# Tree feed-forward: path weights in three bf16 parts, node numbers carried with the sorted rows

**Profiler page.** How to read it: one execution, slowest core, us unless ns; L and a number is a source line. 1 busy time by engine, 2 the same in 40 slices (tenths; PEclk the granted TensorE clock), 3 DMA queues, 4 the chain that set the end, 5 groups by cost and what they waited for, 6 DMA issues and landing times. The chain is left out here.

```text
span 3872.1 us, 53285 instructions
## 1 busy us (share of the span) xinstructions
PE 3044.4 (79%) x16470; PEld 2310.0 (60%) x16471; DVE 1958.1 (51%) x7499; ACT 1448.5 (37%) x4400; POOL 2079.9 (54%) x2268
## 2 busy tenths in 40 slices
PE   8799568487799778878777877887787787778777
PEld 3343354256355567676676666666666676667666
DVE  6755413667133565455455455545455545554553
ACT  0266112110042344444444443444444444444443
POOL 0000111213100777777777777777777777777774
PEclk8999789669899889889899888988998988898899
DMA  4221025035523433333333333333333333333332
GB/s 146 97 87 44 19 92 173 25 90 171 194 78 104 131 104 106 105 106 105 106 106 105 106 106 105 106 107 106 106 106 105 105 107 107 106 105 105 106 106 73
DMA packets 198370, 403.39 MB, mean 104 GB/s; under 512 B 43707, under 2 KB 92867, under 8 KB 195524
## 3 DMA queue, kind: packets, MB, share of 16 engines
q0 software_dynamic: 103424, 279.19, 25.0%
q1 hardware_dynamic: 73924, 111.32, 8.7%
q10 hardware_dynamic: 20736, 9.45, 0.9%
HBM read 392.84 MB, written 6.95 MB: 103 GB/s over the span
## 5 line engine op out<-in xcount | busy, mean ns | idle before, releaser
L1750 POOL DMA_INDIRECT table_rows<-in_tables,row_i x2048 | 1945.9, 950 | 674.1 <-issue 619.2
L2131 PE MATMUL psum<-pick_diag,table_rows 128*128 128x128 f32 x4096 | 833.3, 287 | 53.9 <-DMA table_rows<-in_tables,row_i 53.7
L2133 PE MATMUL psum<-table_rows,pick_diag 128*128 128x128 f32 x4096 | 824.5, 284 | 0.0
L2131 PEld LDWEIGHTS psum<-pick_diag,table_rows 128*128 128x128 f32 x4096 | 660.2, 203 | 61.9 <-DMA table_rows<-in_tables,row_i 61.8
L2133 PEld LDWEIGHTS psum<-table_rows,pick_diag 128*128 128x128 f32 x4096 | 655.9, 202 | 0.0
L2202 ACT ACTIVATE pick_diag<-ident,w 128x128 f32<-128x128 f32 x2064 | 630.2, 390 | 0.7 <-PEq L1851 0.7
L2154 PE MATMUL psum<-ring,kv 128*128 128x128 f32 x2238 | 434.2, 375 | 220.5 <-ACT ring L2211 220.5
L2154 PEld LDWEIGHTS psum<-ring,kv 128*128 128x128 f32 x2238 | 403.8, 280 | 253.9 <-ACT ring L2211 253.9
L2261 DVE TENSOR_TENSOR r<-r 128x1 f32<-128x1 f32 x123 | 19.7, 160 | 863.4 <-PE psum L2157 863.4
L2119 PE MATMUL psum<-kv,ring 128*128 128x512 f32 (+3 forms) x648 | 275.5, 557 | 81.7 <-ACT kv L2196 69.7
L2149 PE MATMUL psum<-ident,ring 128*128 128x128 f32 x1119 | 166.8, 286 | 155.7 <-ACT ring L2211 154.0
(11 more groups left out here) (524 smaller groups left out, 4555.0 us busy)
## 6 DMA issues: line engine op xcount, KB each, us to landing
ring<-in_adjT SPq DMA_DIRECT2D x80, 1024.0 KB, 5.2
table_rows<-in_tables,row_i POOLq DMA_INDIRECT x2048, 2.8
ring<-in_fff_w ACTq DMA_DIRECT2D x144, 64.0 KB, 2.2
ring<-in_fff_w SPq DMA_DIRECT2D x144, 64.0 KB, 2.2
ring<-in_fff_w POOLq DMA_DIRECT2D x96, 64.0 KB, 2.7
ew<-in_moe_w SPq DMA_DIRECT2D x8, 514.0 KB, 3.9
l_ew<-in_l_ew SPq DMA_DIRECT2D x1, 1536.0 KB
h_scat<-zero SPq DMA_DIRECT2D x1, 1280.0 KB, 5.3
```

The source lines that it names most:

```text
L1750: pool.indirect_dma_start(rows[:, t % SLOTS, k, :], None, io["tables"], bass.IndirectOffsetOnAxis(ap=row_i[:, t % (2 * SLOTS), k:k + 1], a ...
L2131: pe.matmul(bank[4][:, 2 * KEYS:2 * KEYS + P], rows[:, slot, k, 0:P], diag[:, c % 2, k, :], start=(k == 0), stop=(k == TOP - 1))
L2133: ins = pe.matmul(bank[4][:, 2 * KEYS + P:2 * KEYS + 2 * P], diag[:, c % 2, k, :], rows[:, slot, k, P:2 * P], start=False, stop=(k == TOP ...
```

**Starting point.**

| | us |
|---|---|
| median of 3 runs (lowest, highest) | 3871.07 (3867.27, 3876.24) |
| the profiled execution, its own time | 3873.75 |
| span of the profile | 3872.1 |
| busy in the span: TensorE / VectorE / ScalarE / GpSimd | 3044.4 / 1958.1 / 1448.5 / 2079.9 |
| first scatter starts / last scatter starts | 725.55 / 746.38 |
| load of the sorted rows is issued / first matmul on them | 750.81 / 757.94 |
| last product `scaled` starts | 822.80 |
| node loop: first picked token / last | 831.01 / 959.9 |

**Computes.**

```python
flat_x = layernorm(x)                                  # 2048 x 128
current = jnp.zeros((T,), dtype=jnp.int32)
for _ in range(DEPTH + 1):                             # DEPTH 7: 8 levels
    all_nodes.append(current)
    score = jnp.einsum('td,td->t', flat_x, w1s[current]) + b1s[current]
    all_logits.append(score)
    choice = ((jnp.sign(score) + 1.0) / 2.0).astype(jnp.int32)
    current = current * 2 + choice + 1
path_weights = jax.nn.gelu(jnp.abs(jnp.stack(all_logits, axis=1)), approximate=False)
for i in range(DEPTH + 1):
    t_i = jnp.einsum('td,tdo->to', flat_x, w2s[all_nodes[i]]) + b2s[all_nodes[i]]
    out = out + t_i * path_weights[:, i][:, None]
```

**Change tried.** Each path weight is split into three bf16 values whose sum is the float32 one, and the token's node number at each of the eight levels is computed ahead of the scatter; the 32 bf16 values take the 16 float32 columns behind x in the row. The sorted rows are loaded with four DMAs instead of one. For each chunk of 512 tokens the aux columns are turned, copied and then spread: per level one bf16 matmul sums the three parts of the weight and one gives the node number, which ScalarE copies from PSUM to `node`. The integer shifts of the leaf number over 2048 columns go away.

```diff
+                    link(dve.tensor_copy(node_i[:, LEVELS - 1, :], leaf_n[:, :]))
+                    for l in range(LEVELS - 1):
+                        ins = dve.tensor_scalar(node_i[:, l, :], node_i[:, LEVELS - 1, :], LEVELS - 1 - l, None, ALU.logical_shift_right)
+                    link(ins)
+                    dve.tensor_copy(aux[:, :, 3 * LEVELS:4 * LEVELS], node_i[:, :, :].rearrange("p l t -> p t l"))
...
-                    dve.tensor_copy(rows[:, :, P:P + LEVELS], pw[:, :, :])
+                    link(dve.tensor_copy(aux[:, :, 0:LEVELS], pw[:, :, :]))
+                    link(dve.tensor_tensor(pw_rest[:, :, :], pw[:, :, :], aux[:, :, 0:LEVELS], ALU.subtract))
+                    link(dve.tensor_copy(aux[:, :, LEVELS:2 * LEVELS], pw_rest[:, :, :]))
+                    link(dve.tensor_tensor(pw_rest[:, :, :], pw_rest[:, :, :], aux[:, :, LEVELS:2 * LEVELS], ALU.subtract))
+                    dve.tensor_copy(aux[:, :, 2 * LEVELS:3 * LEVELS], pw_rest[:, :, :])
...
-                    sp.dma_start(srt[:, :, :], t_sorted.rearrange("(t p) c -> p t c", p=P)).then_inc(rows_in, 16)
+                    for q in range(4):
+                        sp.dma_start(srt[:, 4 * q:4 * q + 4, :], tiles[:, 4 * q:4 * q + 4, :]).then_inc(rows_in[q], 16)
...
+                def node_bank(g):
+                    return bank[7 if g % 2 == 0 else 3]
...
-                    for g in range(4 * 9):
-                        l = 8 if g < 4 else g // 4 - 1
-                        if g >= 4:
-                            pe.wait_ge(used_b, g - 3)
-                        pe.matmul(bank[4 + g % 4][:, :], sel[:, l, :], auxT[:, (g % 4) * CW:(g % 4 + 1) * CW],
-                                  start=True, stop=True).then_inc(spread, 1)
...
+                    for q in range(4):
+                        pe.wait_ge(rows_in[q], 16)
+                        if q >= 1:
+                            pe.wait_ge(aux_cp, q)
+                        for i in range(4):
+                            ins = pe.matmul(bank[2][0:AUX, i * P:(i + 1) * P], srt[:, 4 * q + i, P:RW].bitcast(BF16), ident_b[:, :],
+                                            start=True, stop=True)
+                        ins.then_inc(aux_turned, 1)
+                        if q >= 2:
+                            pe.wait_ge(cp, q - 1)
+                        for i in range(4):
+                            ins = pe.transpose(bank[q % 2][:, i * P:(i + 1) * P], srt[:, 4 * q + i, 0:P], ident[:, :])
+                        ins.then_inc(turned, 1)
+                        pe.wait_ge(aux_cp, q + 1)
+                        for l in range(LEVELS):
+                            g = q * LEVELS + l
+                            if g >= 3:
+                                pe.wait_ge(used_b, g - 2)
+                            pe.matmul(bank[4 + g % 3][:, :], sel[:, l, :], auxT[:, q * CW:(q + 1) * CW], start=True, stop=True).then_inc(spread, 1)
+                            if g == 1:
+                                pe.wait_ge(tile_read, 1)
+                            if g >= 2:
+                                pe.wait_ge(node_cp, g - 1)
+                            pe.matmul(node_bank(g)[:, :], sel[:, LEVELS + l, :], auxT[:, q * CW:(q + 1) * CW], start=True, stop=True).then_inc(node_mm, 1)
...
                 @block.scalar
                 def _(act):
                     for q in range(4):
+                        act.wait_ge(aux_turned, q + 1)
+                        act.copy(auxT[:, q * CW:(q + 1) * CW], bank[2][0:AUX, :]).then_inc(aux_cp, 1)
                         act.wait_ge(turned, q + 1)
-                        act.copy(chunk(xsT, q), bank[q][:, :]).then_inc(cp, 1)
...
+                        act.copy(chunk(xsT, q), bank[q % 2][:, :]).then_inc(cp, 1)
+                        for l in range(LEVELS):
+                            g = q * LEVELS + l
+                            act.wait_ge(node_mm, g + 1)
+                            act.copy(node[:, l, q * CW:(q + 1) * CW], node_bank(g)[:, :]).then_inc(node_cp, 1)
...
-                    for l in range(LEVELS):
-                        if l < LEVELS - 1:
-                            if l >= 2:
-                                dve.wait_ge(sh_used, l - 1)
-                            dve.tensor_scalar(shifted[:, l % 2, :], leaf_b[:, :], LEVELS - 1 - l, None, ALU.logical_shift_right).then_inc(sh_set, 1)
-                        for q in range(4):
-                            dve.wait_ge(spread, 4 * (l + 1) + q + 1)
-                            dve.tensor_tensor(scaled[:, l, q * CW:(q + 1) * CW], chunk(xsT, q), bank[4 + q][:, :], ALU.mult).then_inc(used_b, 1)
+                    for g in range(4 * LEVELS):
+                        q, l = g // LEVELS, g % LEVELS
+                        if l == 0:
+                            dve.wait_ge(cp, q + 1)
+                        dve.wait_ge(spread, g + 1)
+                        dve.tensor_tensor(scaled[:, l, q * CW:(q + 1) * CW], chunk(xsT, q), bank[4 + g % 3][:, :], ALU.mult).then_inc(used_b, 1)
```

More of the change, by code:

```diff
@@ L1146, in build @@
                 rank_f = sb("rank_f", [P, NT], scope=s1)
+                leaf_n = sb("leaf_n", [P, NT], scope=s1)
+                node_i = sb("node_i", [P, LEVELS, NT], I32, s1)
+                pw_rest = sb("pw_rest", [P, NT, LEVELS], scope=s1)
+                aux = rows[:, :, P:RW].bitcast(BF16)
                 x_mm, ssq_set, rooted, row_cp, scored, step, path_done, g_in, g_out, cnt_done, w_set, wn_turned, wn_cp, iota_set, rank_set, ones_set = (
@@ L1207, in _ @@
                     dve.tensor_copy(ones_b[:, :], ones[:, :]).then_inc(ones_set, 1)
-                    dve.memset(rows[:, :, P + LEVELS + 1:RW], 0.0)
                     dve.memset(on[:, :, 0:1], 1.0)
@@ L1234, in _ @@
                     link(dve.tensor_tensor(at[:, :, :], leaf_hot, leaf_f[:, :].unsqueeze(1).broadcast_to([P, NT, LEAVES]), ALU.mult))
-                    link(dve.tensor_reduce(rows[:, :, P + LEVELS], at[:, :, :], AX, ALU.add))
+                    link(dve.tensor_reduce(leaf_n[:, :], at[:, :, :], AX, ALU.add))
+                    link(dve.tensor_copy(node_i[:, LEVELS - 1, :], leaf_n[:, :]))
[3 more added lines that the diff above has]
+                    dve.tensor_copy(aux[:, :, 3 * LEVELS:4 * LEVELS], node_i[:, :, :].rearrange("p l t -> p t l"))
                     dve.wait_ge(cnt_done, 1)
@@ L1275, in build @@
                 xsT = hT
[L1277 to L1281, removed]
+                AUX = 4 * LEVELS
+                ident_b = ring[:, 0, 0:P // 2].bitcast(BF16)
+                auxT = ring[0:AUX, 3, 0:N // 2].bitcast(BF16)
+                sel = sb("sel", [AUX, 2 * LEVELS, P], BF16, s2)
+                which = sb("which", [AUX, 2 * LEVELS], scope=s2)
+                leaf_t = sb("leaf_t", [NT, RW - P], scope=s2)
+                first_leaf = sb("first_leaf", [NT, 1], scope=s2)
                 reach_i = sb("reach_i", [NT, NP], I32, s2)
@@ L1290, in build @@
                 tmp = t128
-                rows_in, leaf_in, turned, aux_turned, cp, aux_cp, io_set, step, reach_set, tile_mm, spread, used_b, sh_set, sh_used, leaf_set = (
-                    sem(f"srt_{k}", s2) for k in ("rows_in", "leaf_in", "turned", "aux_turned", "cp", "aux_cp", "io_set", "step", "reach_set",
-                                                  "tile_mm", "spread", "used_b", "sh_set", "sh_used", "leaf_set"))
+                leaf_in, turned, aux_turned, cp, aux_cp, io_set, consts, step, reach_set, tile_mm, tile_read, spread, used_b, node_mm, node_cp = (
+                    sem(f"srt_{k}", s2) for k in ("leaf_in", "turned", "aux_turned", "cp", "aux_cp", "io_set", "consts", "step", "reach_set",
+                                                  "tile_mm", "tile_read", "spread", "used_b", "node_mm", "node_cp"))
+                rows_in = [sem(f"srt_rows_in{q}", s2) for q in range(4)]
                 @block.sync
                 def _(sp):
-                    sp.dma_start(leaf_t[:, :], t_sorted.rearrange("(t p) c -> t p c", p=P)[:, 0, P:P + LEVELS + 1]).then_inc(leaf_in, 16)
-                    sp.dma_start(srt[:, :, :], t_sorted.rearrange("(t p) c -> p t c", p=P)).then_inc(rows_in, 16)
-                    sp.wait_ge(rows_in, 16)
+                    tiles = t_sorted.rearrange("(t p) c -> p t c", p=P)
+                    sp.dma_start(leaf_t[:, :], t_sorted.rearrange("(t p) c -> t p c", p=P)[:, 0, P:RW]).then_inc(leaf_in, 16)
+                    for q in range(4):
+                        sp.dma_start(srt[:, 4 * q:4 * q + 4, :], tiles[:, 4 * q:4 * q + 4, :]).then_inc(rows_in[q], 16)
+                    for q in range(4):
+                        sp.wait_ge(rows_in[q], 16)
                 @block.gpsimd
@@ L1322, in _ @@
-                    pe.wait_ge(reach_set, 1)
[L1323 to L1326, removed]
-                    for g in range(4 * 9):
-                        l = 8 if g < 4 else g // 4 - 1
-                        if g >= 4:
-                            pe.wait_ge(used_b, g - 3)
```

(38 more changed lines are left out.)

**After the run.** Change in run time: -0.64%.

The changed kernel takes 3846.98 us (median of five runs, 3838.89 to 3850.6) against 3871.07 us before (five runs as well): a ratio of 0.9936 with a 95% interval of 0.9923 to 0.9949, so between 20 and 30 us less. The profiled execution took 3846.1 us, with a span of 3844.5 us.

What follows compares the result with a forecast made beforehand. TensorE was taken to bound the sorted-row preparation: its last product near 758.5 + 27.5 + 8 = 794 us instead of 823.5, 29.5 us gained, less 2.5 lost, net 27. Forecast 3844 us, range 3836 to 3854.

Steps and rivals of the forecast that it cites:

- 64 spreads: In the sorted-row preparation, 64 bf16 matmuls at 0.43 us each replace 36 float32 ones: 27.5 us instead of 58.
- four chunk ends: At each of four chunks TensorE turns columns and rows and waits for ScalarE's copy: 2 us each, 8 us in all.
- The start: First spread of the sorted-row preparation, forecast near 758.5 us instead of 764.7, from earlier rows and fewer transposes before it.
- The loss ahead of the scatter: About a dozen small VectorE operations more, 0.1 to 0.25 us each, on the chain before the scatter: 2.5 us lost.
- The 1.6 us per float32 spread: In the old sorted-row preparation, 36 float32 spreads in 58.05 us of TensorE time were taken as 1.6 us each.
- The first reason: At the start of the sorted-row preparation, the first chunk of rows should land about 2 us before 757.94.
- The rival: Two-bank node copies each cost a 1.8 us round trip, 32 times: 66 us, kernel about 3875 us; chance slower 0.01.
- the prediction's 27 us: Net gain forecast for the kernel: 29.5 us from the sorted-row preparation less 2.5 us lost ahead of the scatter.

**Why the prediction was right.**

**The main cause: a float32 spread costs four bf16 ones, on the engine that bounds the block.** A spread is a matmul with a selector that brings one row of weights or node numbers onto all 128 partitions. The forecast was that 64 bf16 spreads cost less than 36 float32 ones, because TensorE was the limit. That is what happened. The stretch from the first spread to the last product fell from 58.8 to 32.9 us, with TensorE busy for 32.54 us of it. With the weight spreads alone put back to float32 the kernel took 3891.09 us, and each such spread held TensorE for 1.71 us against 0.43 us. With bf16 spreads alone in the kernel before, it took 3849.85 us, and the stretch 33.0 us. The Trainium skill, page "TensorE: Matmul & The Clock Gate", section "Wait — 56ns, not 53.3ns?", says that back-to-back matmuls start N / 1.2 GHz apart on a cold array. The trace agrees for bf16: 0.43 us at 512 columns and a granted clock of 0.50. The clock did not make the gain: it was no higher in the stretch after the change (0.50) than before (0.53).

**The terms of the sum.** Expected were 27.5 us for 64 spreads plus 8 us for four chunk ends (turning the next 512 tokens and waiting for ScalarE's copy), 35.5 us from the first spread to the last product; measured were 32.9 us. The sum counted one chunk end twice: the first chunk is turned ahead of the first spread, whose forecast start already held it, and only three more lie in the stretch. A chunk end took 1.7 us rather than 2 (8.52 us a chunk less 16 spreads of 0.43). The start was to move from 764.7 to 758.5 us, which is 8.1 us after the first load of the kernel before (750.43 us); it came 8.5 us after the first load instead of 14.3. The loss ahead of the scatter, by about a dozen small VectorE operations, was put at 2.5 us. From the first matmul of the tree's scores to the first scatter it was 725.55 - 675.6 = 50.0 us before and 724.70 - 672.4 = 52.3 us after: 2.3 us. The 1.6 us per float32 spread was an average over two clocks: the first four, of the leaf number, took 0.86 us each at a clock of 1.00, and the 32 of the weights 1.71 us each at 0.50.

**The right size of the start, for a partly wrong reason.** The prediction gave two reasons for the earlier start: the first chunk's load would land sooner, and the other chunks' transposes would no longer come first. The first reason failed. With one load in place of the four the first spread came 8.53 us after the first load was issued, with four 8.54 us. What sets that start is the chain of GpSimd's index patterns, one comparison on VectorE and the tile-count matmul, which ends where even the whole load has landed. What moved the first spread forward is the order of TensorE's work: only one chunk is turned ahead of it, not all four.

**The rival fell.** With two PSUM banks for the node numbers, each of ScalarE's 32 node copies could have cost a full round trip with TensorE, 1.8 us a step, and eaten the gain. Copies came every 0.85 us, the time of two spreads.

**The traces and the timed medians.** Between the first score matmul and the first picked token of the node loop the traces show 155.4 us before and 125.2 us after, 30.2 us less; for this block the prediction's 27 us was a little low. The timed medians differ by 24.1 us. The last stage, whose instructions are the same in all these kernels, took 2617.6 us from its first table gather to the end in the profile before and 2622.0 us after; with one load it took 2618.0, with the bf16 parts alone 2625.7, with the weight spreads in float32 2628.8 us. So the trace pair gives 4.4 us back in a stage that the change does not touch, and that stage varies by more than this. That the forecast of 3844 us came within 3 us of the median is therefore in part luck: the block gained 3 us more than forecast, the median 3 us less. For the same reason the 10.5 us by which the order by chunks starts its spreads earlier than the bf16 parts alone (19.1 against 8.5 us) are seen in the traces but not resolved in the medians, 3846.98 against 3849.85 us; part of that start is the interleaving described below, and how much of it the kernel's time keeps stays open.

**What to carry to other kernels.**

Where TensorE fills a stretch with float32 matmuls that only select or broadcast, splitting the values into three bf16 parts and summing them in the contraction makes one bf16 matmul of a float32 one: 0.43 us instead of 1.71 us here. Look for the engine that takes over (VectorE's copies, shifts and products, 32.5 of 33.0 us, when only the bf16 parts were used), since that sets what the next step is worth. Before splitting a load, ask what the first consumer waits for besides it: here a chain of 7 us hid a load of 6.3 us, and splitting the load brought nothing.

**What the runs showed of the hardware that was not expected.**

- A busy TensorE did not keep the higher clock. In the kernel before, the transposes ran at a clock of 0.50 and, from 761.84 us on, of 0.97. The spreads began at 1.00 (764.7 to 768.2 us) and fell to 0.50 (770 to 823 us) although TensorE was busy for 58.05 of 58.8 us. The weight loads show the fall; a float32 spread has two of them, 0.43 us apart at first and then 0.85 us:

```profile
766.96 0.18 PEld L1331 LDWEIGHTS psum<-ring,sel 9*128 9x128 f32 x1 [0.24 <-issue]
767.39 0.18 PEld L1331 LDWEIGHTS psum<-ring,sel 9*128 9x128 f32 x1 [0.24 <-issue]
...
770.51 0.33 PEld L1331 LDWEIGHTS psum<-ring,sel 9*128 9x128 f32 x1 [0.52 <-DVE ring L1366]
771.36 0.33 PEld L1331 LDWEIGHTS psum<-ring,sel 9*128 9x128 f32 x1 [0.52 <-issue]
```

In the changed kernel TensorE was busy for 32.54 of 32.90 us and kept a granted clock of 0.50, the 1.2 GHz level; with float32 weight spreads it was 74.36 of 75.20 us and still 0.50. The clock rose in the eight matmuls behind the spreads, which clear the accumulators (1.00 from 795.8 to 797.6 us), and was 0.99 in the node loop, at 98.26 us busy of 130.40. The Trainium skill, page "TensorE: Matmul & The Clock Gate", section "What's actually happening", says that "activity releases the throttle"; that TensorE looks busy in the profile was not enough here. Spreads use 9 or 32 rows of weights and the node products 128, but float32 transposes with 128 rows, alternating with bf16 turns, stayed at 0.50 as well, at 10.02 us busy of 10.06. What makes the difference was not tried.
- Alternating float32 transposes with bf16 matmuls was slow. With the bf16 parts alone in the old order, a pair of one transpose and one bf16 turn took 0.63 us (759.74 to 760.37 us), 16 pairs 10.0 us, at a clock of 0.50. Before, a pair of two float32 transposes started every 0.43 us at the low clock (758.21 and 758.64 us). In the changed kernel, four bf16 turns and then four transposes took 1.6 us (756.49 to 758.08), 0.40 us a pair, at 0.50 as well. The same instructions took longer mixed than grouped by type; why was not tried.
- Float32 spreads with 32 rows of weights took the same 1.71 us as those with 9 rows before, whose products on VectorE came every 1.71 us: the rows of the selector had no price at the clock of 0.50.
- GpSimd stood still beside a cast on VectorE, on the chain that sets the start of the block. While the cast that writes the selector ran, four index patterns, 0.14 to 0.19 us each in the kernel before, took about 1 us each and ended together at 752.0 to 752.1 us:

```profile
750.74 1.22 DVE L1384 CAST sel<-which 32x2048 bf16<-32x2048 f32 x1
750.75 0.14 POOL L1325 IOTA reach_i<- 16x24 int32 x1
750.86 1.17 POOL L1326 IOTA pair_i<- 128x24 int32 x1
```

The comparison behind the patterns came 4.9 us after the first load (754.46 less 749.54), against 4.1 us before (754.57 less 750.43). With one load it was the same (748.88 and 748.99 us); beside the cast of 1152 columns in the kernel with the bf16 parts alone, 1.34 us long, no pattern was held up. That the cast is the cause is not shown: no run moved it.
